# Softmax attention over 1,024 tokens: the turned blocks moved by four 512 KB transfers a group, the inverse transfers issued by the sync queue

## What was changed

Four changes that belong together:

- ScalarE's exponential reads the scores with a step of 4 elements (`m q j` from `m j q`), so that key 4j + q of a row of 128 lands in block q, place j. It still writes `probs` contiguously.
- With that order, partition 4j + q of `pt_raw` takes quarter q of partition j of `turned`, so a slab is one transfer of 32 partitions x 16 KB to 128 partitions x 4 KB.
- The semaphore of a slab rises by 16 a group and no longer by 64.
- The store and the spread of the inverse row sums leave ScalarE's queue and are issued by SPq behind the moves of a group: the spread of the group before, then the store of this one.

```diff
-INV_STORE_LAG, INV_SPREAD_LAG = GROUP + 1, GROUP + 5
...
-        MOVE_COUNT = 16 * BLOCKS
+        MOVE_COUNT = 16
...
+        def by_quarter(row):
+
+            return row.rearrange("p (m j q) -> p m q j", m=TILES, q=BLOCKS)
...
-                for q in (0, 2, 1, 3):
-                    sp.dma_start(pt_raw[q * BLOCK:(q + 1) * BLOCK, a, :],
-                                 turned[a * BLOCK:(a + 1) * BLOCK, buf, q].rearrange("p m t i -> p (m t i)"),
-                                 ).then_inc(moved[a], 16)
+                sp.dma_start(pt_raw[:, a, :], turned[a * BLOCK:(a + 1) * BLOCK, buf].rearrange("p q m t i -> p (q m t i)"),
+                             ).then_inc(moved[a], 16)
...
+            def transfers(group, g, first=False):
+                moves(group, g % 2)
+                if not first:
+                    spread_inverses(group - 1, (g - 1) % PAIR_GROUPS)
+                store_inverses(group, g)
...
             for g in range(PAIR_GROUPS):
-                moves(g, g % 2)
+                transfers(g, g, first=(g == 0))
             with sp.Fori(1, PAIRS) as pair:
                 for g in range(PAIR_GROUPS):
-                    moves(pair * PAIR_GROUPS + g, g % 2)
+                    transfers(pair * PAIR_GROUPS + g, g)
+            spread_inverses(PAIRS * PAIR_GROUPS - 1, PAIR_GROUPS - 1)
...
-                nc.scalar.activation(probs[:, j % PROBS, :], scores[j % 2][:, :], ACT.Exp, bias=neg_max[:, s:s + 1],
+                nc.scalar.activation(probs[:, j % PROBS, :].rearrange("p (m q j) -> p m q j", m=TILES, q=BLOCKS),
+                                     by_quarter(scores[j % 2]), ACT.Exp, bias=neg_max[:, s:s + 1],
                                      scale=1.0, accum_out=row_sum[:, s:s + 1]).then_inc(exp_ready, 1)
...
-                event = lagged(pair, j, INV_STORE_LAG)
-                if event:
-                    store_inverses(event[0] * PAIR_GROUPS + event[1], event[1])
-                event = lagged(pair, j, INV_SPREAD_LAG)
-                if event:
-                    spread_inverses(event[0] * PAIR_GROUPS + event[1], event[1])
```

More of the change, by code:

```diff
@@ L198, in moves, with store_inverses, spread_inverses @@
                     move(group, buf, a)
+            def store_inverses(group, g):
+                sp.wait_ge(inv_ready, group + 1)
+                sp.sem_inc(sp_waits)
+                after(sp, inv_spread[g % 2], (group - g % 2) * 8)
+                sp.sem_inc(sp_waits)
+                slot = g % (INVERSES // GROUP) * GROUP
+                sp.dma_start(inverses[g % 2], inv_sum[:, slot:slot + GROUP]).then_inc(inv_stored[g % 2], 16)
+            def spread_inverses(group, g):
+                sp.wait_ge(inv_stored[g % 2], (group - g % 2) * 8 + 16)
+                sp.sem_inc(sp_waits)
+                after(sp, scaled_ready, group - 1)
+                sp.sem_inc(sp_waits)
+                row = inverses[g % 2].rearrange("p t -> (p t)").partition_broadcast(P)
+                sp.dma_start(inv_rows[:, g % 2, :], row).then_inc(inv_spread[g % 2], 16)
+            def transfers(group, g, first=False):
[3 more added lines that the diff above has]
+                store_inverses(group, g)
             for rnd in range(STAT_ROUNDS):
```

## What the kernel has to compute

```python
# x: (32, 128, 32, 32) fp32: 32 batches, 128 channels, 1,024 tokens
mean, var = x.mean(axis=(0, 2, 3)), x.var(axis=(0, 2, 3))
t = (x - mean) * rsqrt(var + 1e-5) * gamma + beta
t = t.reshape(B, C, H * W).transpose(0, 2, 1)
q, k, v = split(t @ W_kqv.T + b_kqv)
attn = softmax(einsum('bnc,bmc->bnm', q, k) / sqrt(C))
o = einsum('bnm,bmc->bnc', attn, v) @ W_proj.T + b_proj
return o.transpose(0, 2, 1).reshape(B, C, H, W) + x
```

## Baseline

| what | value |
|---|---|
| time, median of 3 runs | 921.76 us (913.04 to 923.64) |
| time of the profiled execution | 914.44 us |
| span of the profiled execution | 912.6 us |
| PE, PEld busy | 828.9 us (91%), 675.1 us (74%) |
| DVE busy | 805.8 us (88%) |
| ACT, POOL busy | 692.3 us (76%), 690.3 us (76%) |
| queue q1 (issued by SPq), share of 16 DMA engines | 63.7%, 153.16 MB |
| queue q10 (issued by ACTq) | 18.4%, 48.64 MB |
| mean DMA rate | 221 GB/s |

### Its profile

The page is one execution under the profiler, slowest core; times in us unless marked ns, Lnnn a source line. Parts: engine busy times, 40 slices in busy tenths (PEclk is TensorE's granted clock), DMA queues, the critical chain, the costliest instruction groups (busy, mean ns, idle before and its releaser), DMA issues.

```text
span 912.6 us, 14716 instructions
## 1 busy us (share of the span) xinstructions
PE 828.9 (91%) x3789; PEld 675.1 (74%) x3789; DVE 805.8 (88%) x908; ACT 692.3 (76%) x1005; POOL 690.3 (76%) x325
## 2 busy tenths in 40 slices
PE   1057999999999999989999999999999999999986
PEld 1035888787788788878888888888788878787874
DVE  7979989998899899979999999998899999898981
ACT  1058888887888788878888888888788878887861
POOL 0005888888788898877888888887788878887884
PEclk9999999999999999999999999999999999999998
DMA  9927788888898888878888988889888888898784
GB/s 339 409 91 173 185 228 224 215 221 201 224 243 229 216 219 214 221 190 241 231 225 219 230 213 224 210 224 244 226 209 226 220 214 210 223 247 222 194 226 132
DMA packets 82683, 201.94 MB, mean 221 GB/s; under 512 B 28912, under 2 KB 29424, under 8 KB 82672
## 3 DMA queue, kind: packets, MB, share of 16 engines
q1 hardware_dynamic: 54336, 153.16, 63.7%
q10 hardware_dynamic: 28336, 48.64, 18.4%
HBM read 50.60 MB, written 16.91 MB: 74 GB/s over the span
## 4 chain that ended last, share of the span: by engine, by line
PE 37%; DVE 16%; SPq 13%; DMA 11%; issue 11%; POOL 6%; ACT 3%; ACTq 1%; DVEq 1%; POOLq 0%
PE value_sums L634 15%; SPq L192 13%; DMA pt_raw<-turned 10%; POOL pt_low L245 6%; PE scores L611 6%; PE scores L612 5%; PE scores L613 5%; DVE neg_max L484 5%; DVE turned L495 5%; DVE stats L442 2%; PE projected L596 2%; PE projected L589 2%; DVE value_sums L508 1%; ACT pt_high L340 1%; PE projected L590 1%
## 5 line engine op out<-in xcount | busy, mean ns | idle before, releaser
L245 POOL TENSOR_TENSOR pt_low<-pt_raw,pt_high 128x1024 fp32r<-128x1024 f32 x256 | 614.4, 2404 | 146.3 <-ACT pt_high L340 123.6
L495 DVE STREAM_TRANSPOSE turned<-probs 128x1024 f32<-128x1024 f32 x256 | 315.4, 1232 | 42.4 <-DMA pt_raw<-turned 41.2
L347 ACT ACTIVATE probs<-scores,neg_max 128x1024 f32<-128x1024 f32 x256 | 285.8, 1117 | 79.5 <-DVE neg_max L484 77.6
L340 ACT CAST pt_high<-pt_raw 128x1024 fp32r<-128x1024 f32 x256 | 267.7, 1046 | 79.3 <-DMA pt_raw<-turned 54.3
L484 DVE TENSOR_REDUCE neg_max<-scores 128x1 f32<-128x1024 f32 x256 | 308.4, 1205 | 19.9 <-PE scores L613 19.8
L611 PE MATMUL scores<-u_high,y_high 128*128 128x512 f32 x512 | 208.0, 406 | 17.3 <-DVE y_low L474 8.7
L612 PE MATMUL scores<-u_low,y_high 128*128 128x512 f32 x512 | 200.7, 392 | 0.0
L613 PE MATMUL scores<-u_high,y_low 128*128 128x512 f32 x512 | 200.3, 391 | 0.0
L634 PE MATMUL value_sums<-pt_high,v_high 128*128 128x512 f32 x512 | 140.0, 397 | 6.7 <-ACT pt_high L340 6.7
L634 PE MATMUL value_sums<-pt_high,v_low 128*128 128x512 f32 x512 | 137.1, 391 | 0.0
L634 PE MATMUL value_sums<-pt_low,v_high 128*128 128x512 f32 x512 | 136.5, 389 | 0.0
(11 more groups left out here) (61 smaller groups left out, 509.7 us busy)
## 6 DMA issues: line engine op xcount, KB each, us to landing
pt_raw<-turned SPq DMA_DIRECT2D x1024, 128.0 KB, 3.0
turned<-in_x SPq DMA_DIRECT2D x32, 512.0 KB, 8.8
inv_rows<-inverses ACTq DMA_DIRECT2D x64, 256.0 KB, 3.8
out_dram<-x_in ACTq DMA_DIRECT2D x32, 512.0 KB, 5.2
x_in<-in_x ACTq DMA_DIRECT2D x28, 512.0 KB, 4.7
x_in<-in_x SPq DMA_DIRECT2D x4, 512.0 KB, 6.9
inverses<-inv_sum ACTq DMA_DIRECT2D x64, 2.0 KB, 2.2
w_in<-in_w_kqv ACTq DMA_DIRECT2D x1, 192.0 KB, 4.2
```

What stands on the lines that cost most here:

```text
L245: nc.gpsimd.tensor_tensor(slab(pt_low[:, buf, a]), pt_raw[:, a, :], slab(pt_high[:, buf, a]).bitcast(F32), ALU.subtract).then_inc(pt_low_r ...
L340: nc.scalar.copy(pt_high[:, buf, a].rearrange("p m i -> p (m i)"), pt_raw[:, a, :]).then_inc(pt_high_ready, 1)
L347: nc.scalar.activation(probs[:, j % PROBS, :], scores[j % 2][:, :], ACT.Exp, bias=neg_max[:, s:s + 1], scale=1.0, accum_out=row_sum[:, s:s ...
L495: nc.vector.transpose(turned[:, buf, :, :, t, :].rearrange("p q m i -> p m q i"), probs[:, j % PROBS, :].rearrange("p (m q j) -> p m q j", ...
```

## A guess before measuring

The prediction took TensorE and VectorE, nearly full, as the bound, with moves between them. A third of some 42 us of VectorE's DMA wait, 14 us, came off 921.8 us, giving 908 us, between 890 and 929.

## On the chip

The edit cost 7.7% of the run time.

The changed kernel takes 991.88 us (median of 4 runs, 985.76 to 992.36) against 921.57 us before (913.04 to 923.64): ratio 1.077, 95% interval 1.071 to 1.084. It is slower by 7.7%, outside the range that was forecast.

What follows compares the result with a forecast made beforehand.

Steps and rivals of the forecast that it cites:

- TensorE and VectorE bound the kernel, with the moves in between: Steady part: TensorE and VectorE nearly full; the chain changes between them and the moves, SPq's issues and DMA holding 24%.
- Four issues and a landing, 5.4 us, become one issue and the landing of 512 KB, 5.8 us, and probably a microsecond less: One slab's move: latency hardly falls, from 4 x 0.591 + 3.0 = 5.4 us to 5.8 us, probably less inside SBUF.
- the microsecond less: Landing of the 512 KB move: probably a microsecond below the 5.8 us total, because it stays inside SBUF.
- the only gain in the sum: VectorE's 29.0 us DMA wait in 550 is some 42 us over 800 us; a third, 14 us, counted as gained.
- Twelve issues fewer free the sync queue, from 9.5 us a group to 2.4, and what goes is the queueing: Sync queue: sixteen issues at 0.591 us fill 9.5 us of about 13 us a group, four 2.4; slabs stop queueing.
- ScalarE loses two issues a group: ScalarE's queue: two issues a group fewer, given no size.
- The inverse spread has over 10 us, so it blocks nothing: Inverse spread, now behind the moves: over 10 us until VectorE needs it, so it should block nothing.
- The exponential with a step of 4 elements costs little: ScalarE's strided exponential: little cost, since VectorE's scaling reads PSUM with a larger step at 689 ns for 512 elements.
- The strongest way to the other side: Exponential slows to about 1.5 us, or moves land after 6 us and VectorE's waits double: 942 us; over 2% slower 0.18.

## Looking back

### Why the prediction was wrong

**What happened.** The kernel became slower because one launch that reads 32 partitions and writes 128 is served worse by the 16 DMA engines than four launches of the same bytes. (A slab is the 512 KB that come from 32 partitions of `turned`, a quarter of a group.) A mean 4 KB packet of the moves took 329 ns after and 253 ns before, and a slab landed 8.1 us after its issue, where a quarter slab had landed after 3.1. With the single launch split again into four, to the same destinations and with all else of the changed kernel kept, the time fell from 991.9 to 894.9 us: the single launch alone costs 97 us. With the single launch kept but reading all 128 partitions, each into itself, the packets took 168 ns and the kernel 880.3 us.

**TensorE and VectorE bound the kernel, with the moves in between.** Right before, no longer after. The chain shows it: TensorE held 37% of it before and 16% after, GpSimd with the transfers 48% after. `pt_raw` has one buffer a slab, so issue, landing, ScalarE's cast and GpSimd's subtraction form a loop. By the medians of the two traces it was 8.9 us of a 13.1 us group before and 12.1 of 14.1 after; that this loop sets the pace is argued from these sums and not shown.

**Four issues and a landing, 5.4 us, become one issue and the landing of 512 KB, 5.8 us, and probably a microsecond less.** This is the step that failed. The landing was taken from an output store of 512 KB, 5.2 us, which reads 128 partitions; the move reads 32. The measured sum is 0.56 + 8.1 = 8.7 us, and no row stood for the microsecond less. With it fell the only gain in the sum, 14 us out of VectorE's wait of 29.0 us for moves: that wait grew to 52.8 us. The kernel before already hinted that the moves were not free to speed up: only a fifth of its 4 KB packets ran at 159 ns. I read the landing row of another transfer and no packet row of this one.

**Twelve issues fewer free the sync queue, from 9.5 us a group to 2.4, and what goes is the queueing.** The four issues took 2.23 us by their median, but behind them the spread took 1.91 and the small store 2.63 us to issue, 6.8 in all. The freed time was worth nothing: the sync queue waited 205 of 550 us for GpSimd to release a slab, where it had waited 10 us before. With the single launch kept and each block left on its own partitions it waited for GpSimd as long, 218 us, and the kernel was the fastest of all, with slabs that landed after 3.2 us. Twelve issues fewer pay only if the data move at least as fast.

**ScalarE loses two issues a group.** Named, but given no term in the sum. It is the part of the change that pays most: with only the inverse transfers moved to the sync queue, the kernel takes 897.5 us against 918.7 us, ratio 0.979 (0.974 to 0.984), more than the 14 us that I forecast for the change as a whole. ScalarE's "issue" time ahead of its casts, 18.4 us of 550 before, is gone there, and VectorE's wait for moves fell from 29.0 to 14.4 us.

**The inverse spread has over 10 us, so it blocks nothing.** Right in the steady part. Behind the large moves the scaling waits 18.7 us for the spread, in two waits after 920 us of the span, where the work runs out. The other direction counts far more. With the large moves and the inverse transfers still on ScalarE's queue, the issue of a spread took 2.82 us instead of 0.37, that of an output store 1.98 instead of 0.37, ScalarE stood still 146 of 550 us in "issue" ahead of its casts, and the kernel took 1066.8 us. The same issuer that saves 21 us with small moves saves 75 us with large ones.

**The exponential with a step of 4 elements costs little.** Right: 1,114 ns against 1,117 ns. With the new key order and four launches a slab, and all else as before, the kernel took 910.6 us against 918.7, ratio 0.990 (0.987 to 0.994).

**The strongest way to the other side: the large moves land later than 6 us and the waits of VectorE double, 942 us.** This was the mechanism, and its price was too low. VectorE's wait for moves went from 29.0 to 52.8 us in 550, but ScalarE's went from 33.8 to 72.5, and the slow moves also held up the other transfers on the same DMA engines: ScalarE waited 35.9 us for x and 12.9 us for output stores, 1.2 us and nothing before. I counted one engine's wait where four waits grew.

**How the launch is divided.** The Trainium skill, DMA: Bandwidth & Descriptors, The descriptor swizzle, says that in a transfer to 128 partitions engine 8 * (p >> 6) + ((p >> 2) & 7) writes destination p; since partition 4j + q comes from source j, sources 0 to 3 are then read by engines 0 to 3. The Trainium skill, SBUF — State Buffer, Door 1: The DMA port swizzle, puts four neighbouring partitions on one port. So by the two pages four engines would read one port at a time, if the engines go through their partitions in step. The traces fit in part: 21% of the packets take 550 ns and more, near four times the undisturbed 159 ns, and none does where each partition moves to itself; but 48% of the packets of the same launches run at 170 ns or less. The trace does not name the engine of a packet, and two launches a slab, each to 64 partitions, took 957.7 us, in between; they are not transfers to 128 partitions, so this run neither bears the rule out nor refutes it.

**What stays open.** That the crowding is on the source side rather than between the crossing paths of sources and destinations is not shown: the run without it changed both, as each partition then moved to itself. A single launch from 128 partitions to 128 others, or one from 32 partitions in the destination order of before, was not tried. How any launch is divided among the engines was not measured. So it is shown that this launch, as one, costs the time, and not shown why.

### What to carry to other kernels

Before merging transfers, price the data by a transfer with the same partitions on both sides, not by one of the same size; and look at the packets' durations: the DMA engines were 84% busy between 300 and 850 us before, and yet four in five of the 4 KB packets of the moves took over 170 ns, against 159 undisturbed. A launch saved was worth nothing here, as the landing grew where each slab has one buffer. Issuing from a compute engine's queue is a cost of that engine: moving the two inverse transfers a group off ScalarE gave 21 us, the new key order with small launches 8, and the single launch took 97 away. A change of several parts should be timed in parts.

### What the runs showed of the hardware

Issuing is not always cheap. On the sync queue behind the large, slow moves, the issue of the 2 KB store took 2.63 us in the median; on ScalarE's queue before, 0.34 us. These are the two lines, of the kernel after and of the kernel before, 300 to 850 us:

```profile
L209 SPq DMA_DIRECT2D inverses<-inv_sum x39: 1348/2630/4136, 307.3 to 845.0; - x39
```

```profile
L358 ACTq DMA_DIRECT2D inverses<-inv_sum x42: 342/344/356, 303.4 to 837.1; - x42
```

It is not the size of the moves alone: with launches just as large that leave each block on its partitions, the same store took 0.64 us to issue. Nor is every queue slowed. The issue of an output store on ScalarE's queue took 1.98 us where the inverse transfers stood in that queue beside the large moves (first line), and 0.38 us in the kernel after, where they did not (second line):

```profile
L377 ACTq DMA_DIRECT2D out_dram<-x_in x18: 1567/1981/2595, 317.0 to 848.0; - x18
```

```profile
L383 ACTq DMA_DIRECT2D out_dram<-x_in x19: 357/379/399, 326.0 to 835.4; - x19
```

The Trainium skill, DMA: Bandwidth & Descriptors, Issuing engines are not separate DMA queues, calls the sequencer's time for starting a transfer usually small beside the transfer. The trace of before agrees, with 0.34 us of issue and 2.2 us of landing. Under the large moves it differs: 2.63 us of issue, and on ScalarE's queue 2.82 us for a spread, and ScalarE does no work in that time.
